# An RWKV time-mix and MLP layer on eight cores: G's rank product and mix taken in turn with the decay's products, steps reordered, and accumulating DMAs for the second unit's mixed tiles V, W, K and R

## The chip, the cores and the metric

The kernel runs on the 8 cores of one Trainium2 chip. Each core takes two of the 16 sequences and shares nothing with the others. The metric is the device time of the slowest core in microseconds (us). Below, PE is TensorE (its weight loads are PEld), DVE is VectorE, ACT is ScalarE, POOL is GpSimd and SP is the queue that issues plain DMAs.

## The reference

```python
xs = pad(x)[:, :-1];  xx = xs - x                        # x: layer-normed input, token shift
m = tanh((x + xx * maa_x) @ w1).reshape(B, T, 5, 32)     # five ranks of 32: w, k, v, r, g
mw, mk, mv, mr, mg = einsum('btfe,fec->fbtc', m, w2)     # (32 -> 256) each
xw, xk, xv, xr, xg = (x + xx * (maa_f + mf) for each f)
r, k, v, g = xr @ W_r, xk @ W_k, xv @ W_v, silu(xg @ W_g)
w = time_decay + tanh(xw @ decay_w1) @ decay_w2          # 256 -> 64 -> 256
# scan over tokens, 16 heads of 16: y = r (S + u k v);  S = S * exp(-exp(w)) + k v
y = group_norm(y) * gamma + beta
time_mix = (y * g) @ W_o
mlp = xn + 0.5 * (silu(ln(xn) @ fc1 + b1) @ fc2 + b2)    # 256 -> 1024 -> 256, weights int - 128, scaled
out = x + time_mix + mlp
```

## The kernel before

A core's 1024 tokens are four units of 256 (0 to 3, a sequence is two units). Channels lie on partitions, 128 at a time in two halves, so most tiles are [128, 2, 256]. All data is fp32. The five engines run five programs that are written out by hand and meet in semaphores; each engine takes its own list strictly in order. PSUM is a ring of seven banks: `tiles()` lists every tile that PE fills in PE's order, a tile's bank is its place in that list modulo 7, and `bank_free` makes PE wait until the tile seven places earlier has been drained by ACT or DVE. An eighth bank holds `y_ps`.

A unit n goes through these steps. `xn_turn` transposes the normed tokens; `shift` (DVE) makes `xx`, `mix_rank` makes `xxx`. `rank(n)` on PE multiplies by w1: 128 columns for W, K, V and R (tile "w1") and 32 columns for G (tile "w1g"); `rank` on ACT takes the tanh of both into `m_sb`. `mixes(n)` are four products of 32 rows, one in each quarter of PE's rows; `mix_g(n)` is a fifth that reads rows 0 to 31. `mix` (ACT) evicts each with its bias, `scale_mix` (DVE) multiplies by `xx`, and then x is added: in units 0 and 1 by DVE (`add_early`), in units 2 and 3 by a DMA that adds into SBUF, issued by POOL (`add_xn`). `project` multiplies V, K, R and G by 256x256 weights. `decay_rank` (64 columns), a tanh, `decay_out` (64 rows) and two Exps make the decay. `levels` (DVE, 12 instructions) prepares keys and queries for blocks of 8 tokens, `scores`, `inside_first` and `inside_last` do the work inside a block; `keys_by_token`, `values_by_token`, `rises` (128 small records of 32x32), `odd_rises` (ACT), `even_rises` and `scan` (DVE) make the state at each block; `times_r` (DVE, four per unit) multiplies it by r, `sum_y` (PE, four column tiles of 32) sums it. `group_norm` and `gate` finish y. `mlp_in` is fc1 in three passes per tile (hi and lo parts), `output` is fc2 (`output_mlp`) and then W_o (`output_mix`).

In the loop over s = 1, 2 unit n = s + 1 is started, unit s is scanned and unit q = s - 1 is finished. The first pass of it also has `scale_fc2`, one DVE instruction that must be done before the first `output_mlp`. Before the loop, DVE runs `moments(2)` (statistics of units 2 and 3, whose x is the last load of the first group) ahead of all of unit 0's `scale_mix`. At the end, PE runs `group_rstd(2)` and then `output_mlp(2, 0)`.

Of the kernel before, what the change touches and what calls it, by code (L numbers as in the profile page):

```python
# [51 lines left out]
RANKS = ["w1", "w1g"]  # L52
MIXES = ["mv", "mw", "mk", "mr", "mg"]
# [8 lines left out]
def tiles():  # L62
# [5 lines left out]
    order = of(0, "xn", *RANKS) + of(1, "xn") + of(0, *MIXES[:-1], *SCALES, "v", "td", "mg", "k", "dw", "r")  # L68
    order += of(1, *RANKS) + of(0, "g") + of(1, *MIXES) + of(2, "xn") + of(0, *SCORES, "kt", "vt", "z")
    order += of(1, "v", "td") + of(0, *RISES) + of(1, "k", "dw", "r", "g") + of(2, *RANKS)  # L70
    order += of(0, *FCS) + of(1, "z", *SCORES)
    for s in range(1, last):
        n, q = s + 1, s - 1
        order += of(s, "kt", "vt") + of(n, *MIXES[:-1]) + of(s, FCS[0]) + of(n, "mg") + of(q, "var") + of(s, *RISES)
        order += of(s, *FCS[1:3])
        if n < last:
            order += of(n + 1, "xn")
        order += of(s, FCS[3]) + of(n, "v", "td", "k") + of(q, "rstd") + of(n, "dw", "r", "g") + of(q, *OUTS) + of(n, "z")
        if n < last:
            order += of(n + 1, *RANKS)  # L80
        order += of(n, *SCORES)
# [26 lines left out]
def time_mix_and_mlp(nc, x, vectors, time_maa_w1, time_maa_w2, decay_w1, decay_w2, w_proj, w_o,  # L108
                     fc1_q, fc1_s, fc2_q, fc2_s, fc2_b, out):
    ctx = ExitStack()  # L110
    with ctx:
# [10 lines left out]
        w2g_sb = sb("w2g_sb", [TM, C])  # L122
# [33 lines left out]
        xx = sb("xx", [P, CT, TU])  # L156
        xxx = sb("xxx", [P, CT, TU])
        mixed = [sb(f"mixed{f}", [P, CT, TU]) for f in range(MIX)]
        m_sb = sb("m_sb", [P, 2, TU])
        tdh = sb("tdh", [TD, TU])  # L160
# [86 lines left out]
        mix_added = [sem(f"mix_added{f}") for f in range(MIX)]  # L247
# [75 lines left out]
        def mixed_up(eng, n, f):  # L323

            if n < 2:
                eng.wait_ge(mix_ready, n * COUNT + order(f))
            else:
                eng.wait_ge(mix_added[f], (n - 1) * 16)
# [4 lines left out]
        def _(sp):  # L333
# [13 lines left out]
            with nc.allow_non_contiguous_dma(reason="weights, once"):  # L347
# [4 lines left out]
                sp.dma_start(w2g_sb[:], time_maa_w2[HALF_RANK]).then_inc(rank_loaded, 16)  # L352
# [35 lines left out]
        def _(pool):  # L388
# [61 lines left out]
            for n in range(2, UNITS):  # L450
                for f in MIX_ORDER:
                    add_xn(n, f)

        @block.tensor
        def _(pe):
# [33 lines left out]
            def rank(n):  # L489
                pe.wait_ge(xxx_ready, n + 1)  # L490
                for name, cols in zip(RANKS, (slice(0, P), slice(P, MIX * TM))):
                    fill(name, n, sum_of(half(0), [(w1_sb[:, c, cols], xxx[:, c]) for c in range(CT)]))

            def mixes(n):
# [4 lines left out]
                for a in range(CT):  # L499
                    for f in MIX_ORDER[:-1]:  # L500
                        rank_rows = slice(TM * f, TM * f + TM)
                        last = nc.tensor.matmul(bank(TILE_OF[f], n)[:, half(a)], w2_sb[rank_rows, a * P:(a + 1) * P],  # L502
                                                m_sb[rank_rows, 0], start=True, stop=True)
# [3 lines left out]
            def mix_g(n):  # L507
                drained(pe, "w1g", n)
                fill("mg", n, [p for a in range(CT) for p in sum_of(half(a), [
                    (w2g_sb[:, a * P:(a + 1) * P], m_sb[0:TM, 1])])])  # L510

            def decay_rank(n):
# [3 lines left out]
                fill("td", n, sum_of(half(0), [(dw1_sb[:, c], mixed[W_][:, c]) for c in range(CT)]))  # L516

            def decay_out(n):
                drained(pe, "td", n)
                fill("dw", n, [p for a in range(CT) for p in sum_of(half(a), [(dw2_sb[:, half_w(a)], tdh[:])])])  # L520
# [12 lines left out]
            def spread_scales():  # L533
# [3 lines left out]
                for k, name in enumerate(SCALES):  # L537
# [172 lines left out]
            mix_g(1)  # L710
# [19 lines left out]
            mlp_in(0, 6)  # L730
            z_turn(1)
            scores(1)
            sum_y(0, 2)
            for s in range(1, UNITS - 1):
# [23 lines left out]
                sum_y(s, 2)  # L758
                project(n, G_, "g")
                output(q, 0)  # L760
# [15 lines left out]
            mlp_in(u, 6)  # L776
            group_rstd(u - 1)
            output_mlp(u - 1, 0)
# [15 lines left out]
        def _(act):  # L794
# [46 lines left out]
            def rank(n):  # L841
                if n > 0:
                    act.wait_ge(tile_filled, after("mg", n - 1))
                for k, rows in enumerate((P, TM)):
                    filled(RANKS[k], n)
                    activation(m_sb[0:rows, k], pair(RANKS[k], n)[0:rows, 0], ACT.Tanh).then_inc(act_drained, 1)
# [8 lines left out]
            def decay_rank(n):  # L855
                filled("td", n)
                activation(tdh[:], pair("td", n)[0:TD, 0], ACT.Tanh).then_inc(act_drained, 1)
# [140 lines left out]
            decays(0)  # L998
            receptances(0)

            rank(1)
            gates(0)
            for f in MIX_ORDER:
# [12 lines left out]
            decays(1)  # L1016
            receptances(1)
            gates(1)
            second_norm(1)
            rank(2)  # L1020
            for f in range(0, FT, 2):
                mlp_silu(0, f)
# [5 lines left out]
            for s in range(1, UNITS - 1):  # L1028
# [8 lines left out]
                mix(n, G_)  # L1037
# [11 lines left out]
                decays(n)  # L1049
                receptances(n)  # L1050
                gates(n)
# [3 lines left out]
                residual(q)  # L1055
                squares(s)
# [449 lines left out]
```

## Time and profile before

| | |
|---|---|
| three timed runs | median 206.8 us (206.58 to 207.29) |
| the profiled execution | 205.77 us; the span of its slowest core, 7, is 204.0 us (cores 201.6 to 204.0) |
| PE, DVE, ACT, POOL busy on core 7 | 181.5, 155.1, 115.4, 27.6 us |
| granted TensorE clock, mean of core 7 | 0.941 |

Times of rows are us from the start of the span on core 7. A row of a timeline gives start, duration, engine, line, operation, output<-input, and how many records it merges; in brackets stands how long the engine was idle before it and what ended that. A matmul in fp32 leaves two records with 256 columns each. In "128*64" the first number is the rows of the array in use and the second its columns.

### The profile page before, as it was taken

What the parts mean: (1) busy time and instruction counts of PE and PEld (TensorE: products, weight loads), DVE (VectorE), ACT (ScalarE), POOL (GpSimd) and SP (SyncE); (2) the same over time, 40 slices, a digit from 0 to 9 for tenths busy, and PEclk for the clock granted to TensorE, in tenths of its full rate; (3) what the DMA queues carried; (4) which work ended last, traced back from release to release, by engine and by line L of the source; (5) the groups of instructions that cost most, each with busy time, mean ns of one, the idle gap of its engine ahead of it and who ended that gap; (6) DMA issues with size and microseconds to landing.
All of it is one profiled execution on the core that took longest, in us unless ns stands there. A gap on an engine that the chain in (4) does not pass through costs nothing.

```text
span 204.0 us, 4056 instructions; the slowest of 8 cores (201.6 to 204.0 us)
## 1 busy us (share of the span) xinstructions
PE 181.5 (89%) x1610; PEld 134.5 (66%) x1610; DVE 155.1 (76%) x264; ACT 115.4 (57%) x233; POOL 27.6 (14%) x66
## 2 busy tenths in 40 slices
PE   7478699999799459999999998999999993999993
PEld 6342567577577136896677777967778792866872
DVE  3462999999999497999999397899862899941512
ACT  2345278899962807888770559679523779200100
POOL 3562830000000000560000005600000000000000
PEclk9997599999999966999999999699999998599999
DMA  4899800000000000294000102940000100000101
GB/s 126 198 305 289 282 6 2 2 0 3 0 3 0 0 3 0 33 162 68 0 2 3 51 2 32 161 71 0 0 3 11 40 3 0 3 0 0 56 0 51
DMA packets 8837, 10.05 MB, mean 49 GB/s; under 512 B 913, under 2 KB 8433, under 8 KB 8689
## 3 DMA queue, kind: packets, MB, share of 16 engines
q1 hardware_dynamic: 6098, 7.17, 11.9%
q0 software_dynamic: 2720, 2.62, 9.0%
q8 instruction: 13, 0.21, 0.4%
q14 instruction: 6, 0.05, 0.1%
HBM read 6.12 MB, written 1.05 MB: 35 GB/s over the span
## 4 chain that ended last, share of the span: by engine, by line
PE 39%; DVE 8%; ACT 7%; issue 2%; DVEq 0%
PE ring L648 15%; PE ring L461 8%; PE y_ps L619 4%; DVE z_buf L1294 4%; PE ring L654 4%; PE ring L550 2%; PE ring L591 2%; ACT vx L908 2%; ACT mixed L852 1%; DVE start L1284 1%; ACT y L967 1%; DVE fc_sb L1140 1%; PE ring L574 1%; PE ring L683 1%; ACT start L924 1%
## 5 line engine op out<-in xcount | busy, mean ns | idle before, releaser
L1294 DVE TENSOR_TENSOR z_buf<-start,rk 128x2048 f32<-128x2048 f32 x16 | 35.8, 2287 | 2.4 <-PE y_ps L619 2.3
L648 PE MATMUL ring<-fc_sb,y 128*128 128x256 f32 x128 | 31.9, 406 | 0.4 <-DVE fc_sb L1140 0.4
L648 PEld LDWEIGHTS ring<-fc_sb,y 128*128 128x128 f32 x128 | 25.8, 205 | 5.4 <-issue 1.6
L433 POOL DMA_DIRECT2D mixed<-xnT x10 | 12.5, 2157 | 90.8 <-DVE mixed L1171 90.8
L619 PE MATMUL y_ps<-z_buf,gather 128*32 128x256 f32 x256 | 18.3, 413 | 5.0 <-DVE z_buf L1294 5.0
L461 PE MATMUL ring<-hT_hi,fc_hi 128*128 128x256 f32 x64 | 19.6, 307 | 0.0
L461 PE MATMUL ring<-hT_lo,fc_hi 128*128 128x256 f32 x64 | 18.5, 290 | 0.0
L461 PE MATMUL ring<-hT_hi,fc_lo 128*128 128x256 f32 x64 | 18.5, 289 | 0.0
L967 ACT ACTIVATE y<-ring,vec 128x256 f32<-128x256 f32 x32 | 13.4, 490 | 7.5 <-PE ring L461 7.5
L852 ACT ACTIVATE mixed<-ring,vec 128x256 f32<-128x256 f32 x40 | 15.5, 504 | 1.6 <-PE ring L502 0.9
L619 PEld LDWEIGHTS y_ps<-z_buf,gather 128*32 128x32 f32 x256 | 7.2, 115 | 13.4 <-DVE z_buf L1294 6.5
L1171 DVE TENSOR_TENSOR mixed<-mixed,xx 128x512 f32<-128x512 f32 x20 | 13.5, 685 | 1.3 <-ACT mixed L852 1.0
L461 PEld LDWEIGHTS ring<-hT_hi,fc_hi 128*128 128x128 f32 x64 | 12.7, 198 | 2.7 <-issue 1.9
L461 PEld LDWEIGHTS ring<-hT_lo,fc_hi 128*128 128x128 f32 x64 | 12.6, 198 | 0.0
L461 PEld LDWEIGHTS ring<-hT_hi,fc_lo 128*128 128x128 f32 x64 | 12.6, 197 | 0.0
L806 ACT ACTIVATE xn_tok<-x_sb,ln 128x256 f32<-128x256 f32 x8 | 4.4, 593 | 12.7 <-POOL ln L422 12.7
L461 PE MATMUL ring<-mixed,wv_sb 128*128 128x256 f32 x32 | 9.2, 438 | 2.4 <-DVE mixed L1176 2.4
L908 ACT ACTIVATE vx<-ring,here 128x512 f32<-128x512 f32 x16 | 9.8, 710 | 1.7 <-PE ring L574 1.7
L461 PEld LDWEIGHTS ring<-mixed,wv_sb 128*128 128x128 f32 x32 | 6.8, 224 | 5.1 <-DVE mixed L1176 3.9
L1284 DVE TENSOR_TENSOR_SCAN start<-grow,start 128x1056 f32<-128x1056 f32 x4 | 9.4, 2358 | 0.4
L1275 DVE SCALAR_TENSOR_TENSOR start<-ring,parity,start 128x128 f32<-128x128 f32 x32 | 8.6, 343 | 1.0 <-ACT start L924 0.9
L461 PE MATMUL ring<-mixed,wg_sb 128*128 128x256 f32 x32 | 7.9, 391 | 1.4 <-DVE start L1275 1.4
(148 smaller groups left out, 361.8 us busy)
## 6 DMA issues: line engine op xcount, KB each, us to landing
mixed<-xnT POOLq DMA_DIRECT2D x10, 256.0 KB, 6.4
y<-fc_q SPq DMA_DIRECT2D x1, 1024.0 KB, 8.6
fc_sb<-fc_q SPq DMA_DIRECT2D x1, 1024.0 KB, 11.0
sc<-fc_s SPq DMA_DIRECT2D x1, 1024.0 KB, 10.7
out<-resid SPq DMA_DIRECT2D x3, 256.0 KB, 2.2
x_sb<-x SPq DMA_DIRECT2D x2, 256.0 KB, 3.4
x_sb<-x SPq DMA_DIRECT2D x1, 512.0 KB, 11.0
wv_sb<-W_v SPq DMA_DIRECT2D x1, 256.0 KB, 5.1
```

The costliest lines, as they stand in the source:

```text
L433: nc.gpsimd.dma_start(mixed[f][:, :, :], xnT[:, :, tok(n, 1)], accum_op=ALU.add).then_inc(mix_added[f], 16)
L461: last = nc.tensor.matmul(ring[0:rows, AT[name, u] % RING, part], w, m, start=start, stop=stop)
L619: last = nc.tensor.matmul(y_ps[rows, g // 2], gather[:, k], z[:, i * 2 + lo, a], start=(k == 0), stop=(k == STRIPES - 1))
L648: nc.tensor.matmul(out, y1[q % 2][:, f, t * P:(t + 1) * P], fc2_sb[:, f], start=(f == 0), stop=False)
L654: last = nc.tensor.matmul(out, y_sb[q % 2][:, c, t * P:(t + 1) * P], wo_sb[:, c], start=False, stop=(c == CT - 1))
L852: last = activation(mixed[f][:, a], pair(TILE_OF[f], n)[:, a], ACT.Identity, bias=vec[:, k:k + 1])
L908: last = activation(vx[:, i].rearrange("p t c -> p (t c)"), bank("vt", u), ACT.Copy, scale=here[:, i:i + 1])
L967: last = activation(y1[u % 2][:, f + k], pair(f"fc{f}", u)[:, k], ACT.Silu, bias=vec[:, FC1B + f + k:FC1B + f + k + 1])
L1171: tt(m, m, xx[:, :, :], ALU.mult).then_inc(mix_scaled, 1)
L1275: last = nc.vector.scalar_tensor_tensor(s, own[:, :, t], parity[:, 0:1], s, ALU.mult, ALU.add)
L1284: nc.vector.tensor_tensor_scan(s, grow[:, :, :].rearrange("p l i -> p (l i)"), s, 0.0, ALU.mult, ALU.add).then_inc(scan_done, 1)
L1294: tt(z_of(u, g)[:, :, :, :], start[:, g * lanes:(g + 1) * lanes, 0:BLOCKS].unsqueeze(3).to_broadcast([P, lanes, BLOCKS, STEP]), rk[u % 2][ ...
```

## The change

G's rank product loses its own tile "w1g". Its weights are the 32 columns behind the decay's 64, so its result goes to partitions 64 to 95 of tile "td", by matmuls issued in turn with the decay's. One tanh of 96 partitions makes both, and G's second weights `w2g_sb` lie on partitions 64 to 95, so that `decay_out` issues the decay's (64 rows) and G's (32 rows) products in turn, into the banks "dw" and "mg". G is therefore mixed later: ACT's `mix(n, G_)` follows `decays(n)`. G's x is now added by DVE in all units (`g_mixed`), and V, W, K and R of unit 1 get theirs from POOL's DMAs. `xx` has two buffers. The order of steps changes on all engines.

```diff
-    order = of(0, "xn", *RANKS) + of(1, "xn") + of(0, *MIXES[:-1], *SCALES, "v", "td", "mg", "k", "dw", "r")
+    order = of(0, "xn", "w1", *MIXES, *SCALES[:2], "v", "td") + of(1, "xn") + of(0, *SCALES[2:], "k", "dw", "mg", "r")
...
-        order += of(s, "kt", "vt") + of(n, *MIXES[:-1]) + of(s, FCS[0]) + of(n, "mg") + of(q, "var") + of(s, *RISES)
-        order += of(s, *FCS[1:3])
+        order += of(s, "kt", "vt") + of(n, *MIXES) + of(s, FCS[0]) + of(q, "var") + of(s, *FCS[1:3], *RISES)
...
 # gpsimd
-            for n in range(2, UNITS):
-                for f in MIX_ORDER:
+            for n in range(1, UNITS):
+                for f in MIX_ORDER[:-1]:
                     add_xn(n, f)
 # tensor
             def decay_rank(n):
...
+                for c in range(CT):
+                    nc.tensor.matmul(to[0:TD], dw1_sb[:, c], mixed[W_][:, c], start=(c == 0), stop=(c == CT - 1))
+                    last = nc.tensor.matmul(to[TD:TD + TM], w1_sb[:, c, P:MIX * TM], xxx[:, c],
+                                            start=(c == 0), stop=(c == CT - 1))
+                last.then_inc(tile_filled, 1)
             def decay_out(n):
...
+                for a in range(CT):
+                    decay = nc.tensor.matmul(bank("dw", n)[:, half(a)], dw2_sb[:, half_w(a)], tdh[0:TD],
+                                             start=True, stop=True)
+                    if a == CT - 1:
+                        decay.then_inc(tile_filled, 1)
+                    last = nc.tensor.matmul(bank("mg", n)[:, half(a)], w2g_sb[TD:TD + TM, half_w(a)], tdh[TD:TD + TM],
+                                            start=True, stop=True)
+                last.then_inc(tile_filled, 1)
...
             rank(0)
-            xn_turn(1)
             mixes(0)
-            spread_scales()
+            spread_scales(0, 2)
             project(0, V_, "v")
             decay_rank(0)
-            mix_g(0)
+            xn_turn(1)
+            spread_scales(2, 4)
...
             project(1, R_, "r")
-            project(1, G_, "g")
-            rank(2)
             mlp_in(0, 0)
             mlp_in(0, 2)
+            project(1, G_, "g")
             sum_y(0, 0)
...
                 mixes(n)
                 mlp_in(s, 0)
-                mix_g(n)
                 group_var(q)
-                rises(s)
                 mlp_in(s, 2)
                 mlp_in(s, 4)
+                rises(s)
...
                 sum_y(s, 2)
+                output(q, 0)
                 project(n, G_, "g")
-                output(q, 0)
                 sum_y(s, 3)
...
+            output_mlp(u - 1, 0)
             group_rstd(u - 1)
-            output_mlp(u - 1, 0)
             sum_y(u, 0)
 # scalar
             xn(0)
-            normalise(1)
             act.wait_ge(rank_loaded, RANK_LOADS * 16)
             rank(0)
-            xn(1)
             for f in MIX_ORDER[:-1]:
                 mix(0, f)
-            normalise(2)
+            normalise(1)
             values(0)
             decay_rank(0)
-            mix(0, G_)
+            xn(1)
...
             decays(0)
+            mix(0, G_)
             receptances(0)
+            normalise(2)
             rank(1)
             gates(0)
...
                 decays(n)
+                mix(n, G_)
                 receptances(n)
-                gates(n)
...
                 residual(q)
+                gates(n)
 # vector
             centre_wv()
-            moments(2)
             for f in MIX_ORDER[:-1]:
                 scale_mix(0, f)
                 add_early(0, f)
-            scale_fc1()
+            scale_fc1(0, 2)
+            scale_fc1(2, 4)
+            shift(1)
+            mix_rank(1)
             scale_mix(0, G_)
             add_early(0, G_)
-            shift(1)
-            mix_rank(1)
+            moments(2)
             split_fc1()
...
             scan(0)
+            scale_mix(1, G_)
+            add_early(1, G_)
             times_r(0, 0)
             times_r(0, 1)
+            shift(2)
+            mix_rank(2)
             levels(1)
-            split_z(1)
             times_r(0, 2)
             times_r(0, GROUPS - 1)
+            split_z(1)
...
                 inverse(q)
-                scale_mix(n, G_)
                 even_rises(s)
                 scan(s)
...
                 gate(q)
+                scale_mix(n, G_)
+                add_early(n, G_)
                 carry_over(s + 1)
                 if s == 1:
                     scale_fc2()
...
             times_r(u, 1)
+            times_r(u, 2)
             group_norm(q)
             gate(q)
-            times_r(u, 2)
             times_r(u, 3)
```

## Rows read from the trace of the kernel before

**Rows 1.** The page: the granted clock in 40 slices of the span, in tenths.

```profile
PEclk9997599999999966999999999699999998599999
```

**Rows 2.** The chain that ended last: start, duration, engine, tile, line.

```profile
91.55 5.80 DVE z_buf L1294 x3
...
102.15 2.22 DVE fc_sb L1140
...
104.61 3.69 PE ring L648 x16
...
172.49 0.43 ACT rstd_wide L949
...
173.65 5.97 PE ring L648 x16
...
182.55 3.45 PE ring L648 x16
```

**Rows 3.** Timeline of the first 34 us, units 0 and 1.

```profile
10.37 2.08 PE L461 MATMUL ring<-xxx,w_sb 128*128 128x256 f32 x8 [1.13 <-DVE xxx L1164]
...
13.66 0.62 ACT L846 ACTIVATE m_sb<-ring 128x256 f32<-128x256 f32 x2
...
15.55 3.03 ACT L852 ACTIVATE mixed<-ring,vec 128x256 f32<-128x256 f32 x8 [0.46 <-PE ring L502]
...
18.85 1.41 DVE L1085 BATCH_NORM_STATS2 x_stats<-x_sb 128x6 f32<-128x256 f32 x4 [5.40 <-DMA x_sb<-x]
...
22.05 3.44 PE L461 MATMUL ring<-mixed,wv_sb 128*128 128x256 f32 x8 [2.45 <-DVE mixed L1176]
...
23.42 1.09 ACT L806 ACTIVATE xn_tok<-x_sb,ln 128x256 f32<-128x256 f32 x2 [4.83 <-POOL ln L422]
...
31.32 2.28 DVE L1135 TENSOR_TENSOR fc_lo<-y,fc_hi 128x2048 fp32r<-128x2048 f32 x1
...
33.56 0.65 DVE L1186 TENSOR_TENSOR e<-e,rk 128x512 f32<-128x512 f32 x1
```

**Rows 4.** Timeline where unit 1 is projected and unit 0's first times_r stands.

```profile
42.69 1.97 PE L461 MATMUL ring<-mixed,wv_sb 128*128 128x256 f32 x8
...
57.72 4.49 DVE L1294 TENSOR_TENSOR z_buf<-start,rk 128x2048 f32<-128x2048 f32 x2
```

**Rows 5.** PE's timeline where the array's form changes between groups.

```profile
82.51 1.13 PE L461 MATMUL ring<-m_sb,w2g_sb 32*128 32x256 f32 x4
83.57 1.06 PE L632 MATMUL ring<-head_mean,y_sq 128*128 128x16 f32 x8
...
93.05 1.08 PE L461 MATMUL ring<-mixed,dw_sb 128*64 128x256 f32 x4
94.06 1.07 PE L619 MATMUL y_ps<-z_buf,gather 128*32 128x256 f32 x16
95.06 1.99 PE L461 MATMUL ring<-mixed,wk_sb 128*128 128x256 f32 x8
...
114.96 2.01 PE L461 MATMUL ring<-xxx,w_sb 128*128 128x256 f32 x8
116.90 2.16 PE L550 MATMUL ring<-e,head_ones 128*64 128x256 f32 x16
```

**Rows 6.** POOL's adds: issue of unit 2's five, and time to landing of all ten.

```profile
83.70 6.35 POOL L433 DMA_DIRECT2D mixed<-xnT  x5 [56.15 <-DVE mixed L1171]
...
DMA to landing us min/median/max: 4.5/6.4/8.8
```

**Rows 7.** Busy time of each engine in two stretches around PE's longest wait.

```profile
67.50:73.45 5.95, 1.00 (x6) 0.12 (x2) 3.40 (x5) 2.98 (x7) 0.00 (x0) 0.95 0.00 0
73.45:80.90 7.45, 7.45 (x61) 4.46 (x61) 6.20 (x9) 3.17 (x6) 0.00 (x0) 0.59 0.01 2
```

**Rows 8.** The list of waits: who waited for whom, total, times, longest.

```profile
DVE hT_lo L1121 <- ACT hT_hi L837: 6.5, 3, 2.5
...
PE ring L641 <- ACT rstd_wide L949: 3.5, 1, 3.5
```

More of the change, by code:

```diff
@@ L246, in time_mix_and_mlp @@
         mix_ready = sem("mix_ready")
-        mix_added = [sem(f"mix_added{f}") for f in range(MIX)]
+        g_mixed = sem("g_mixed")
+        mix_added = [sem(f"mix_added{f}") for f in range(MIX - 1)]
         decay_ready = sem("decay_ready")
@@ L490, in rank @@
                 pe.wait_ge(xxx_ready, n + 1)
-                for name, cols in zip(RANKS, (slice(0, P), slice(P, MIX * TM))):
-                    fill(name, n, sum_of(half(0), [(w1_sb[:, c, cols], xxx[:, c]) for c in range(CT)]))
+                fill("w1", n, sum_of(half(0), [(w1_sb[:, c, 0:P], xxx[:, c]) for c in range(CT)]))
             def mixes(n):
@@ L502, in mixes @@
                         last = nc.tensor.matmul(bank(TILE_OF[f], n)[:, half(a)], w2_sb[rank_rows, a * P:(a + 1) * P],
-                                                m_sb[rank_rows, 0], start=True, stop=True)
+                                                m_sb[rank_rows], start=True, stop=True)
                         if a == CT - 1:
                             last.then_inc(tile_filled, 1)
[L507 to L510, printed above, removed]
             def decay_rank(n):
@@ L515, in decay_rank @@
                     pe.wait_ge(decay_loaded, 32)
[L516 removed]
+                bank_free(pe, AT["td", n])
+                to = bank("td", n)[:, half(0)]
+                for c in range(CT):
[3 more added lines that the diff above has]
+                last.then_inc(tile_filled, 1)
             def decay_out(n):
                 drained(pe, "td", n)
[L520 removed]
+                bank_free(pe, AT["dw", n])
+                bank_free(pe, AT["mg", n])
+                for a in range(CT):
[6 more added lines that the diff above has]
+                last.then_inc(tile_filled, 1)
             def project(n, f, name):
@@ L531, in project, with spread_scales @@
                     (w[:, c, half_w(a)], mixed[f][:, c]) for c in range(CT)])])
-            def spread_scales():
+            def spread_scales(first, last):
                 pe.wait_ge(scales_loaded, 16)
                 pe.wait_ge(consts_ready, 1)
-                for k, name in enumerate(SCALES):
+                for k in range(first, last):
+                    name = SCALES[k]
                     fill(name, 0, [(slice(0, BANK), ones_row[:], sc1_row[:, k * BANK:(k + 1) * BANK], True, True)])
@@ L730, in _ @@
             mlp_in(0, 6)
+            rank(2)
             z_turn(1)
@@ L841, in rank @@
             def rank(n):
+                filled("w1", n)
                 if n > 0:
[L843 to L846, printed above, removed]
+                    act.wait_ge(tile_filled, after(MIXES[-1], n - 1))
+                activation(m_sb[:], bank("w1", n)[:, 0:TU], ACT.Tanh).then_inc(act_drained, 1)
             def mix(n, f):
@@ L856, in decay_rank @@
                 filled("td", n)
-                activation(tdh[:], pair("td", n)[0:TD, 0], ACT.Tanh).then_inc(act_drained, 1)
+                activation(tdh[:], bank("td", n)[0:TD + TM, 0:TU], ACT.Tanh).then_inc(act_drained, 1)
             def decays(n):
@@ L1016, in _ @@
             decays(1)
+            mix(1, G_)
             receptances(1)
+            second_norm(1)
+            mlp_silu(0, 0)
+            mlp_silu(0, 2)
             gates(1)
-            second_norm(1)
+            mlp_silu(0, 4)
+            mlp_silu(0, 6)
             rank(2)
-            for f in range(0, FT, 2):
-                mlp_silu(0, f)
             normalise(3)
@@ L1121, in split_z, with scale_fc1 @@
                 tt(hT_lo[:, :, :], hT[:, :, :], hT_hi[:, :, :].bitcast(F32), ALU.subtract).then_inc(z_split, 1)
-            def scale_fc1():
+            def scale_fc1(first, last):
                 dve.wait_ge(fc1_loaded, 16)
-                for k, name in enumerate(SCALES):
+                for k in range(first, last):
+                    name = SCALES[k]
                     dve.wait_ge(tile_filled, after(name, 0))
@@ L1388, in _ @@
             scale_mix(1, V_)
-            add_early(1, V_)
             scale_mix(1, W_)
-            add_early(1, W_)
             inside_first(0)
-            for f in MIX_ORDER[2:]:
+            for f in MIX_ORDER[2:-1]:
                 scale_mix(1, f)
-                add_early(1, f)
             split_z(0)
-            shift(2)
-            mix_rank(2)
             inside_last(0)
```

48 lines of the change are left out of this document (24 added, 24 removed).

## The prediction

> **What bounds the kernel now.** I began with the page. PE is busy 181.5 us of 204.0 (the table above), and its clock is near full except in a few slices [rows 1]. The reader is to see from this that PE is the densest engine, and that it was slowed after its pauses. The chain of waits then says where PE itself is late [rows 2]: from 91.55 to 104.4 the chain lies on DVE (unit 1's times_r, then scale_fc2), from 104.61 to about 160 mostly on PE, and near 172 on ACT, after which a group of 16 records takes 5.97 us where the same group later takes 3.45. Third, the timeline. At the start DVE stands 5.40 us for the last part of x, with mixed tiles ready from 16.3, and PE's first projection begins at 22.05 [rows 3]. Last the stretches and the waits: in 67.50 to 73.45 PE works 1.00 us, and the 7.45 us behind it are at a mean clock of 0.59, between the levels 1.2 and 2.4 GHz [rows 7]; PE also waits 3.5 us for the tail's rstd [rows 8]. So there are three pauses at which an order can gain, and outside of them a gain on PE counts only where DVE's chain isn't the later one.
>
> **What a change of the array's form costs.** This decides the headline part. Sixteen records of one form take 3.45 us, 0.216 each, so four take 0.86 [rows 2]. Four records of form 128*64 last from 93.05 to the next start at 94.06, 1.01 us; four of 32*128 last 1.06 [rows 5]. So each new form costs 0.15 to 0.20 us. Column tiles of one form do overlap: sum_y's 16 records take 1.00 us, not 3.45 [rows 5]. No row has two forms that alternate on parts of the array which don't touch. Bounds: if they overlap, G's rank product (0.98 us, about half of a rank group, 114.96 to 116.90) and its mix (1.06, and 0.2 as group_var needs no new form) vanish behind the decay's, -2.2 us of PE a unit. If every alternation is paid, decay_rank holds 8 records and four changes, 8 x 0.216 + 4 x 0.13 (0.15 with 64 columns of weights to load, a little less with 32) = 2.25 us, +1.25 over now, and decay_out 8 x 0.216 + 4 x 0.20 = 2.5, +1.45: against the 2.2 removed, +0.5 us a unit. I take the second for the forecast, since every change of form in the trace was paid in full, also after a group that used only half of the columns.
> The Trainium skill (TensorEngine Tiling (Array Packing), Tiling Modes) says that changing the tiling mode, and not just the tile, drains TensorE; by that rule this part costs +0.5 us a unit. Another page of it (TensorE: Matmul & The Clock Gate, Packing small matmuls) lets tiles of other row groups run together, and by that it would give 2.2. Rows 5 agree with the first as far as they go.
>
> **The change step by step.** I follow checkpoints; the first number is with overlap, the second (after a slash) without.
> *Start.* Tanh waits only for w1 (half of the rank group that starts at 10.37), so 11.5 instead of 13.66; mixes and ACT's evictions move up 2.3 us, and DVE, free at 13.4 after centre_wv, has V scaled and added by 15.35: PE projects V at 15.4 and not 22.05 [rows 3]. PE then has V 1.9, decay_rank 1.0/2.25, xn 0.5, two scales 1.9, K 1.9, decay_out 1.05/2.5. But this lead is handed back. mix(0, G) now waits behind fc1_hi, keys and decays on ACT (about 1.9, 1.2, 1.5, then 0.84 of its own, from the last scale at 22.0/23.3) and ends at 27.4/28.7; DVE stands for it, adds G by 28.8/30.1, and only then takes moments(2) (1.8 us) and split_fc1 (2.28). levels(0) starts at 32.9/34.2; it was 33.56 [rows 3]. Behind moments(2) stand POOL's statistics and ACT's normalise(2), 4.6 us after its start as now (18.85 to 23.42 [rows 3]): 33.4/34.7, and rank(1), gates(0) and the four mixes of unit 1 queue behind it. PE idles some 4 us for mixes(1).
> *Unit 1's adds.* DVE loses four adds of 0.69 (gain 2.8). V is scaled at 39.2/40.5, and a first landing in a burst is near the lower end, 4.5 to 6.4 us [rows 6]; I take 5.5. POOL is free by 37.5/38.8. PE projects V(1) at 45.1/46.4 (42.69 [rows 4]), W lands 1.1 later, rises(0) end at 49.9/52.4. DVE's scan would end 3 us early, but scale_mix(1, G) stands ahead of times_r and waits for K's projection, decay_out, the Exps with a table load and mix G: times_r(0, 0) at **58.2/60.6** (57.72 [rows 4]). A lag here holds up everything on DVE.
> *To the loop.* Moving split_z behind times_r takes off its 2.55 us wait (the longest of [rows 8]), shift and mix_rank add 1.55 there: inside_first(1) at 75.3/77.7, 0.4 early / 2.0 late. y_out no longer waits 1.2 for sum_y. rises(1) stand behind two mlp_in (+2.9, less G's 1.3). They, the odd and even rises and the scan bring times_r(1, 0) to **90.6/93.0** (91.55 [rows 2]). ACT's silu(2) and silu(4) stand behind odd_rises, and mlp_in(1, 6) needs their banks: PE waits 3 us, mostly under the scan.
> *First output.* From there 8.9 (times_r), 1.76 (norm, gate), new 1.37 (scale and add G), 0.1, 2.25 (scale_fc2): PE's output_mlp(0, 0) starts at **104.9/107.3** (104.61 [rows 2]). project G, which lay in the shade of this wait, now follows it: +1.85, less 0.98 for the rank product. scores(2) is 1.2/3.6 late. In s = 2 that lag passes through inside_first, mixes and the late rises to sum_y(2, 0): 137.6/140.0 against 136.5, and without overlap decay_out adds 1.45: scores(3) **1.0/4.9 late**. The two DMAs for G that POOL drops free nothing that anyone waits for.
> *Tail.* output_mlp(2, 0) fills the 3.5 us wait [rows 8] and is done at full clock (3.45 for 5.97 [rows 2]). sum_y(3, 0) and (3, 1) follow when z is there; the next wait is for gate, now 2.3 us later behind times_r(3, 2), about 3.1 us of PE. At the end of sum_y(3, 3) 3.3 us are won.
> *Sum.* Against the profiled execution's own span of 204.0: +4.9 - 3.3 = 205.6 without overlap, +1.0 - 3.3 = 201.7 with it. Around the span lie 1.8 us (205.77), and the median of the runs is 1.0 above that execution, so the time is 2.8 over the span: 208.4, or 204.5.
>
> **Rivals.**
> *Overlap works, and the rest is as above (0.28): 204.5.* For it: same-form tiles do overlap [rows 5], and the banks differ. Against: each form change was paid. This is the case on the other side; it is decided where the second of two alternating matmuls starts: within some 0.05 us of the first, and it is true; it needs at least three quarters of the 3.9 us between the sums to be faster at all.
> *Overlap works but pauses cost clock (0.18): 207.9.* PE has new pauses of about 4 us ahead of mixes(1) and V(1), 3.8 ahead of output(0, 0), and 3.1 in the tail. Pauses of 5.0 and 3.5 us were followed by 1.2 GHz [rows 2, 7], where 5.97 - 3.45 = 2.5 us were lost. Two of these at 1.7 on the chain give 204.5 + 3.4. Without overlap the same adds up to 3.4 to the forecast.
> *The parts cancel (0.13): 206.8.* No overlap, but DMAs land after 4.5, and waits that I chained at the start are covered by each other: 1.6 us less.
> *The forecast, no overlap (0.41): 208.4*, own range 207.2 to 211.8.
>
> **How the numbers follow.** Faster by over 0.3% (0.6 us), about what a measurement can tell from no change, holds the first rival and a small part of the others: 0.31. Within it 0.14, slower 0.55. The range starts a little under the first rival, at 203.6, and ends at 211.8, the forecast with its clock losses; under 2 in 10 lie outside.
>
> **What would show it.** In decay_rank and decay_out: starts of alternating records, and the groups' lengths (1.0 and 1.1, or 2.2 and 2.5). DVE's wait for mix(0, G) of about 4 us; ACT's wait in normalise(2) to 33 or more; V(1) at 45 to 46; times_r(0, 0) and (1, 0); PE's wait for scale_fc2; output_mlp(2, 0) without a wait ahead of it and a wait of 3 us for gate. Wrong it is if forms overlap, if PE's clock stays full in all pauses, or if a chain that I laid through ACT is shorter.

## The result: 4.75% slower, 8.3 us above the forecast

Timed again beside the kernel before (206.79 us, 206.58 to 207.29), the changed kernel takes 216.68 us (median of 4 runs, 215.83 to 217.64). The ratio is 1.0475 with a 95% interval of 1.040 to 1.055. The forecast said slower, 208.4, with a range up to 211.8: the sign held, the size did not.

In some executions two or more cores of a die run at a visibly lower clock than the rest (and in one of c4 two cores took 905 us); such cores are left out of all that follows, and where too few whole runs were free of it, no ratio is given but only the mean span of the undisturbed cores. That mean is 212.5 us for the changed kernel, and for the kernel before 202.5 to 203.4 in the four comparisons, so a difference of under 1 us between kernels of different comparisons shows nothing.

The page of the changed kernel, its slowest core 6: span, PE's busy time, and PE's busy share and granted clock in 40 slices, which answer to [rows 1].

```profile
span 215.7 us, 4049 instructions; the slowest of 8 cores (209.9 to 215.7 us)
PE 188.0 (87%) x1610; PEld 135.1 (63%) x1610; DVE 153.7 (71%) x262; ACT 115.0 (53%) x229; POOL 36.7 (17%) x68
...
PE   7479997197999959959997999969999999779993
...
PEclk9995889679999997996999999999999999958999
```

DVE and ACT work no longer than before, PE 6.5 us more (188.0 for 181.5) and POOL 9.1, and the span has grown by 11.7: much of the growth is waiting, and part of PE's goes with a lower clock (0.929 for 0.941). The timeline of the start shows the same steps as [rows 3] and [rows 4], now on core 6: V(0) and K(0) (the projections of unit 0), DVE's wait for mix(0, G), moments(2), levels(0), normalise(2), the mixes and V(1), and DVE's wait ahead of times_r(0, 0).

```profile
15.96 3.78 PE L463 MATMUL ring<-mixed,wv_sb 128*128 128x256 f32 x8 [0.66 <-DVE mixed L1190]
...
25.48 3.66 PE L463 MATMUL ring<-mixed,wk_sb 128*128 128x256 f32 x8
...
33.32 0.69 DVE L1185 TENSOR_TENSOR mixed<-mixed,xx 128x512 f32<-128x512 f32 x1 [5.53 <-ACT mixed L863]
...
34.66 1.40 DVE L1098 BATCH_NORM_STATS2 x_stats<-x_sb 128x6 f32<-128x256 f32 x4
...
38.60 0.66 DVE L1200 TENSOR_TENSOR e<-e,rk 128x512 f32<-128x512 f32 x1
...
40.82 1.10 ACT L818 ACTIVATE xn_tok<-x_sb,ln 128x256 f32<-128x256 f32 x2 [6.62 <-POOL ln L424]
...
42.23 2.09 PE L503 MATMUL ring<-m_sb,w_sb 32*128 32x256 f32 x16 [5.45 <-ACT m_sb L857]
...
51.06 1.99 PE L463 MATMUL ring<-mixed,wv_sb 128*128 128x256 f32 x8 [1.39 <-DMA mixed<-xnT]
...
64.01 0.69 DVE L1185 TENSOR_TENSOR mixed<-mixed,xx 128x512 f32<-128x512 f32 x1 [1.82 <-ACT mixed L863]
...
65.35 2.28 DVE L1308 TENSOR_TENSOR z_buf<-start,rk 128x2048 f32<-128x2048 f32 x1
```

V(0) starts 6 us earlier, about as forecast, and the lead is handed back along a chain of three waits: DVE stands 5.53 us for ACT, ACT 6.62 for POOL, PE 5.45 for ACT. V and K run at about half the clock on this core (3.78 and 3.66 us where 1.99 is the full-clock length). Two cores, 0 and 5, had the full clock in the whole of the first 34 us; on core 0 the same wait of DVE, and levels(0), are

```profile
28.34 0.69 DVE L1185 TENSOR_TENSOR mixed<-mixed,xx 128x512 f32<-128x512 f32 x1 [3.86 <-ACT mixed L863]
...
33.62 0.65 DVE L1200 TENSOR_TENSOR e<-e,rk 128x512 f32<-128x512 f32 x1
```

PE's timeline in decay_rank(1) and decay_out(1): do alternating forms overlap?

```profile
52.99 0.65 PE L516 MATMUL ring<-mixed,dw_sb 128*64 128x256 f32 x2
53.56 0.62 PE L517 MATMUL ring<-xxx,w_sb 128*32 128x256 f32 x2
...
55.24 1.90 PE L605 MATMUL ring<-vx,kt_sb 32*32 32x128 f32 x128
...
58.99 0.70 PE L527 MATMUL ring<-tdh,dw_sb 64*128 64x256 f32 x2
59.62 0.69 PE L531 MATMUL ring<-tdh,w2g_sb 32*128 32x256 f32 x2
...
61.49 1.99 PE L463 MATMUL ring<-mixed,wr_sb 128*128 128x256 f32 x8
```

They do not. The second form starts 0.57 and 0.63 us after the first, and the groups last 2.25 us (52.99 to 55.24) and 2.50 (58.99 to 61.49), the two figures of the forecast.

The timeline up to the first output, the stretch of 91.55 to 104.61 in [rows 2]: times_r(1, 0), G's scale, scale_fc2, output_mlp(0, 0).

```profile
97.82 2.29 DVE L1308 TENSOR_TENSOR z_buf<-start,rk 128x2048 f32<-128x2048 f32 x1
...
110.50 0.69 DVE L1185 TENSOR_TENSOR mixed<-mixed,xx 128x512 f32<-128x512 f32 x1 [2.08 <-ACT mixed L863]
...
111.88 2.25 DVE L1154 SCALAR_TENSOR_TENSOR fc_sb<-fc_sb,sc 128x2048 f32<-128x2048 int32 x1
...
114.39 3.69 PE L662 MATMUL ring<-fc_sb,y 128*128 128x256 f32 x16 [1.64 <-DVE fc_sb L1154]
```

16.6 us, where the kernel before needs 13.1: DVE stands 2.08 us for mix(2, G) with scale_fc2 queued behind it.

The tail on PE, which answers to 172.49 to 182.55 in [rows 2]:

```profile
181.00 3.62 PE L662 MATMUL ring<-fc_sb,y 128*128 128x256 f32 x16
184.70 0.44 PE L655 MATMUL ring<-ident,rstd_wide 128*128 128x128 f32 x2
185.07 2.29 PE L633 MATMUL y_ps<-z_buf,gather 128*32 128x256 f32 x32
190.19 2.07 PE L668 MATMUL ring<-wo_sb,y_sb 128*128 128x256 f32 x4 [2.83 <-DVE y_sb L1355]
192.06 5.64 PE L662 MATMUL ring<-fc_sb,y 128*128 128x256 f32 x16
```

The wait for rstd is gone; a wait of 2.83 us for gate has come, and the 16 matmuls behind it take 5.64 us in place of 3.62. Not on every core: behind the same wait core 2 of the changed kernel stayed at full clock, and so did core 6 of the kernel before behind its wait for rstd. Core 2 of the changed kernel, then core 6 of the kernel before:

```profile
187.32 1.13 PE L668 MATMUL ring<-wo_sb,y_sb 128*128 128x256 f32 x4 [2.83 <-DVE y_sb L1355]
188.29 3.62 PE L662 MATMUL ring<-fc_sb,y 128*128 128x256 f32 x16
```

```profile
174.03 0.44 PE L641 MATMUL ring<-ident,rstd_wide 128*128 128x128 f32 x2 [3.53 <-ACT rstd_wide L949]
174.31 3.62 PE L648 MATMUL ring<-fc_sb,y 128*128 128x256 f32 x16
```

Starts of the same steps, each the median over the 8 cores of the profiled execution, against the forecast without overlap:

```
                      before   after   later by   forecast later by
times_r(0, 0)           58.9    62.5      3.6       2.9
times_r(1, 0)           92.5    94.8      2.3       1.45
output_mlp(0, 0)       105.7   111.4      5.7       2.7
scores(2)              118.0   124.4      6.4       3.6
times_r(2, 0)          134.2   141.5      7.3       3.5  (as sum_y(2, 0))
scores(3)              156.9   165.6      8.7       4.9
output_mlp(3, 0)       187.7   196.9      9.2       1.6
end of the span        202.9   212.2      9.3       1.6
```

So 7.7 us are missing on the median core: 0.7 up to times_r(0, 0), 2.15 from times_r(1, 0) to the first output, 1.0 from scores(2) to times_r(2, 0), 3.9 in the tail (+0.6 measured, -3.3 forecast), and the rest of the steps are right within 0.2 each. The remaining 0.6 of the 8.3 is that the slowest core lies further above the median core than before.

### The profile page after: what moved, and what is told of

It is laid out like the page before. It is cut to its first block and busy times, and to the rows that moved or that the text cites. A ratio compares the mean times of both kernels' runs of the same rounds, so it can differ in the third digit from the quotient of the medians.

```text
span 215.7 us, 4049 instructions; the slowest of 8 cores (209.9 to 215.7 us)
## 1 busy us (share of the span) xinstructions
PE 188.0 (87%) x1610; PEld 135.1 (63%) x1610; DVE 153.7 (71%) x262; ACT 115.0 (53%) x229; POOL 36.7 (17%) x68
## 5 line engine op out<-in xcount | busy, mean ns | idle before, releaser
L662 PE MATMUL ring<-fc_sb,y 128*128 128x256 f32 x128 | 31.4, 402 | 1.6 <-DVE fc_sb L1154 1.6
L435 POOL DMA_DIRECT2D mixed<-xnT x12 | 14.9, 1803 | 78.7 <-DVE mixed L1185 78.7
L1185 DVE TENSOR_TENSOR mixed<-mixed,xx 128x512 f32<-128x512 f32 x20 | 13.5, 694 | 11.0 <-ACT mixed L863 10.9
L633 PE MATMUL y_ps<-z_buf,gather 128*32 128x256 f32 x256 | 17.6, 389 | 2.1 <-DVE z_buf L1308 2.0
L978 ACT ACTIVATE y<-ring,vec 128x256 f32<-128x256 f32 x32 | 13.1, 501 | 4.6 <-PE ring L463 4.6
L463 PEld LDWEIGHTS ring<-hT_hi,fc_hi 128*128 128x128 f32 x64 | 12.1, 189 | 4.8 <-ACT y L978 3.3
L463 PE MATMUL ring<-mixed,wv_sb 128*128 128x256 f32 x32 | 11.0, 504 | 3.8 <-ACT y L978 1.7
L668 PE MATMUL ring<-wo_sb,y_sb 128*128 128x256 f32 x32 | 9.3, 422 | 3.4 <-DVE y_sb L1355 2.8
L463 PEld LDWEIGHTS ring<-mixed,wv_sb 128*128 128x128 f32 x32 | 7.9, 259 | 6.4 <-issue 1.9
L503 PE MATMUL ring<-m_sb,w_sb 32*128 32x256 f32 x64 | 5.5, 467 | 6.0 <-ACT m_sb L857 6.0
L935 ACT ACTIVATE start<-ring,parity 128x256 f32<-128x256 f32 x16 | 6.6, 507 | 7.1 <-PE ring L605 7.1
## 6 DMA issues: line engine op xcount, KB each, us to landing
fc_sb<-fc_q SPq DMA_DIRECT2D x1, 1024.0 KB, 11.7
x_sb<-x SPq DMA_DIRECT2D x1, 512.0 KB, 12.9
```

The costliest lines, as they stand in the source:

```text
L435: nc.gpsimd.dma_start(mixed[f][:, :, :], xnT[:, :, tok(n, 1)], accum_op=ALU.add).then_inc(mix_added[f], 16)
L463: last = nc.tensor.matmul(ring[0:rows, AT[name, u] % RING, part], w, m, start=start, stop=stop)
L633: last = nc.tensor.matmul(y_ps[rows, g // 2], gather[:, k], z[:, i * 2 + lo, a], start=(k == 0), stop=(k == STRIPES - 1))
L662: nc.tensor.matmul(out, y1[q % 2][:, f, t * P:(t + 1) * P], fc2_sb[:, f], start=(f == 0), stop=False)
L668: last = nc.tensor.matmul(out, y_sb[q % 2][:, c, t * P:(t + 1) * P], wo_sb[:, c], start=False, stop=(c == CT - 1))
L935: activation(risen(r), bank(RISES[r], u)[:, TU:].rearrange("p (l t i) -> p l t i", t=TT, i=HERE), ACT.Copy, scale=parity[:, 1:2]).then_inc ...
```

## The experiments

Fourteen kernels were timed. An "interval" below is taken on each undisturbed core between the two starts, and then the median over these cores.

**x1_grouped: two form changes instead of four in each group.** decay_out has the same edit.

```diff
                 for c in range(CT):
                     nc.tensor.matmul(to[0:TD], dw1_sb[:, c], mixed[W_][:, c], ...)
+                for c in range(CT):
                     last = nc.tensor.matmul(to[TD:TD + TM], w1_sb[:, c, P:MIX * TM], xxx[:, c], ...)
```

> The changed kernel, with decay_rank and decay_out issuing the decay's two products first and then G's two, so that the array's form changes twice in a group and not four times. If each change of form is what costs (theory F), decay_rank goes from 2.25 to about 2.0 us and decay_out from 2.50 to 2.1, and the time from 216.7 to some 215. If only the work of G's products and the order of steps count (theory O), the groups keep 2.2 and 2.5 and the time stays within 0.5 us of 216.7.

PE's timeline of this kernel (core 6), the same two groups:

```profile
51.79 1.08 PE L516 MATMUL ring<-mixed,dw_sb 128*64 128x256 f32 x4
52.80 1.05 PE L518 MATMUL ring<-xxx,w_sb 128*32 128x256 f32 x4
53.78 1.90 PE L607 MATMUL ring<-vx,kt_sb 32*32 32x128 f32 x128
...
57.53 1.13 PE L528 MATMUL ring<-tdh,dw_sb 64*128 64x256 f32 x4
58.59 1.13 PE L533 MATMUL ring<-tdh,w2g_sb 32*128 32x256 f32 x4
59.65 1.99 PE L463 MATMUL ring<-mixed,wr_sb 128*128 128x256 f32 x8
```

The groups take 1.99 and 2.12 us, 0.26 and 0.38 less for two changes fewer: 0.13 and 0.19 us a change. The undisturbed cores average 210.5 us, 2.0 under the changed kernel; of that the interval from times_r(2, 0) to scores(3) gives 0.4 and the tail, which has the clock in it, 1.2. Taking the products in turn costs 0.64 us per unit more than this, and is no gain.

**x2b_same_form: zeros make the forms equal.** G's weights are widened with zeros, so that its tile of the array has the form of decay's. The result is the same. (An earlier form of the edit, x2_same_form, in which POOL wrote the zeros, gave no result.)

```diff
-        w1_sb = sb("w1_sb", [P, CT, MIX * TM])
+        w1_sb = sb("w1_sb", [P, CT, P + TD])
-        w2g_sb = sb("w2g_sb", [TD + TM, C])
+        w2g_sb = sb("w2g_sb", [P, C])
...
+            nc.vector.memset(w1_sb[:, :, MIX * TM:], 0.0)
+            nc.vector.memset(w2g_sb[TD + TM:P], 0.0)
...
-                    last = nc.tensor.matmul(to[TD:TD + TM], w1_sb[:, c, P:MIX * TM], xxx[:, c],
+                    last = nc.tensor.matmul(to[TD:P], w1_sb[:, c, P:P + TD], xxx[:, c],
...
-                    last = nc.tensor.matmul(bank("mg", n)[:, half(a)], w2g_sb[TD:TD + TM, half_w(a)], tdh[TD:TD + TM],
+                    last = nc.tensor.matmul(bank("mg", n)[:, half(a)], w2g_sb[TD:P, half_w(a)], tdh[TD:P],
```

> The changed kernel with zeros that widen G's side of the rank product to 64 columns of weights and its mix to 64 rows, so that in each group decay's and G's matmuls are of one form (128*64 and 64*128) on parts of the array that don't touch, still in turn. Theory that only a change of the form is paid (2.25 and 2.50 us now): decay_rank takes 1.0 to 1.2 us, decay_out 1.1 to 1.3, 2.3 to 2.7 us a unit less; on the path of the first output and of scores(2) and (3) some 1.2 to 2.5 each, and the time 210 to 213. Rival, in turn never overlaps, whatever the form: both groups take 1.7 to 2.0 us, 0.3 to 0.7 less each, and the time is 215 to 216.

PE's timeline on core 4:

```profile
49.09 0.43 PE L516 MATMUL ring<-mixed,dw_sb 128*64 128x256 f32 x1
49.09 0.43 PE L517 MATMUL ring<-xxx,w_sb 128*64 128x256 f32 x1
49.35 0.38 PE L516 MATMUL ring<-mixed,dw_sb 128*64 128x256 f32 x1
49.36 0.38 PE L517 MATMUL ring<-xxx,w_sb 128*64 128x256 f32 x1
...
50.10 1.91 PE L605 MATMUL ring<-vx,kt_sb 32*32 32x128 f32 x128
...
53.86 0.48 PE L527 MATMUL ring<-tdh,dw_sb 64*128 64x256 f32 x1
53.87 0.48 PE L531 MATMUL ring<-tdh,w2g_sb 64*128 64x256 f32 x1
...
54.92 1.99 PE L463 MATMUL ring<-mixed,wr_sb 128*128 128x256 f32 x8
```

Now the pairs start within 0.01 us of each other, and the groups last 1.01 and 1.06 us: G's products are free, though half of what they multiply by is zeros. The cost in the changed kernel is therefore the unequal form, not the turn. The undisturbed cores (20 in four executions) average 207.3 us, 5.1 under the changed kernel; from times_r(1, 0) to the first output it is 14.6 us instead of 16.5, and from times_r(2, 0) to scores(3) 22.7 instead of 24.1.

**x3_moments: moments(2) and split_fc1 ahead of G's scale in unit 0.**

```diff
+            moments(2)
+            split_fc1()
             scale_mix(0, G_)
             add_early(0, G_)
-            moments(2)
-            split_fc1()
```

> The changed kernel with moments(2) and split_fc1 ahead of scale_mix(0, G) on DVE, in the 5.5 us in which DVE waits for mix(0, G). Theory O (the start's order is what is lost): levels(0) starts 3.5 to 4 us earlier, normalise(2) and mixes(1) some 5, and the time falls by 3 to 4.5 us to 212 to 213.5. Theory F alone: the gain at the start is swallowed by the next wait for decay_out, and the time falls by under 1.5.

Ratio to before 1.0241 (1.0144 to 1.0338), undisturbed cores 207.8, 4.6 under the changed kernel. On the median core levels(0) starts 3.1 us earlier, V(1) and times_r(0, 0) 4.8, and the lead stays up to scores(3) (4.4). It is a loss as large as that of the forms, and one that the forecast had laid out and priced: DVE's wait for mix(0, G), with moments(2) behind it.

**x4_dve_adds: unit 1's V, W, K and R added by DVE again.**

```diff
             scale_mix(1, V_)
+            add_early(1, V_)
             scale_mix(1, W_)
+            add_early(1, W_)
...
                 scale_mix(1, f)
+                add_early(1, f)
```

> The changed kernel with unit 1's V, W, K and R added by DVE as before, and not by DMAs. If the DMAs are a cause, PE's wait of 1.4 us for V(1) goes and the time falls by 1 to 2 us. If they are covered (DVE has waits of 2.7, 1.3 and 1.8 us there that take up its four adds), the time stays within 0.7 us of 216.7.

Ratio 1.0321 (1.0223 to 1.0419), undisturbed cores 209.4, 3.1 under. But times_r(1, 0) starts only 0.7 us earlier; most of the rest arises in the tail: five cores take 15.8 us there from times_r(3, 0) to output_mlp(3, 0), as core 2 of the changed kernel did. In this kernel the price of the DMAs can't be told from the clock; it is asked again below.

**x5_fc2_first: scale_fc2 ahead of G's scale in the loop.**

```diff
-                scale_mix(n, G_)
-                add_early(n, G_)
                 carry_over(s + 1)
                 if s == 1:
                     scale_fc2()
+                scale_mix(n, G_)
+                add_early(n, G_)
```

> The changed kernel with carry_over and scale_fc2 ahead of scale_mix and add_early for G on DVE. Theory that DVE's wait for ACT's mix(2, G) (2.1 us) and the scale and add behind it (1.4) stand on the path to the first output: output_mlp(0, 0) starts 3 to 3.5 us earlier after times_r(1, 0), at most 13.2 us behind it instead of 16.6, and the time falls by 2 to 3.5, to 213 to 214.5. Rival, PE is late there by itself (project G and rank(2)) and G's tile becomes late for it: the start moves by less than 1 us and the time by less than 1.

Ratio 1.0371 (1.0249 to 1.0492), undisturbed cores 209.7, 2.7 under. The interval from times_r(1, 0) to the first output falls from 16.5 to 14.8 us, not to the 13.2 expected. PE's timeline (core 0) says why:

```profile
109.39 1.99 PE L463 MATMUL ring<-mixed,wr_sb 128*128 128x256 f32 x8
111.32 1.07 PE L633 MATMUL y_ps<-z_buf,gather 128*32 128x256 f32 x16
112.32 3.72 PE L662 MATMUL ring<-fc_sb,y 128*128 128x256 f32 x16
```

No wait stands ahead of the output any more; DVE had been ready at 110.3. PE itself is the bound there, with the two groups of 2.25 and 2.50 us among its work. Two limits lay within 2 us of each other, DVE's and PE's, and the change had raised both.

**x6_tail_back and x7_tail_filled: the tail's order undone, and the tail's order completed.** The second keeps output_mlp(2, 0) ahead of group_rstd and also covers the wait for gate, by output_mlp(2, 1):

```diff
 # tensor, x6 only
+            group_rstd(u - 1)
             output_mlp(u - 1, 0)
-            group_rstd(u - 1)
 # tensor, x7 only
             sum_y(u, 0)
             sum_y(u, 1)
-            output_mix(u - 1, 0)
             output_mlp(u - 1, 1)
+            output_mix(u - 1, 0)
 # vector, both
-            times_r(u, 2)
             group_norm(q)
             gate(q)
+            times_r(u, 2)
```

> The changed kernel with the tail in its order of before: group_rstd ahead of output_mlp(2, 0), times_r(3, 2) behind gate. Theory that the clock took what the new order gives (a new wait of about 2.8 us for gate with 16 matmuls at 1.2 GHz behind it instead of the wait of 3.5 for rstd with the same behind it): the time is the same within 0.6 us, 216 to 217. The forecast's step (3.3 us won in the tail): 219.5 to 220.

> The changed kernel with only its tail in the order that was 5 us faster on the kernel before: output_mlp(2, 0), group_rstd, sum_y(3, 0), (3, 1), output_mlp(2, 1), then output_mix(2, 0), and times_r(3, 2) behind gate. Theory that the changed tail gains nothing because its wait moved to gate and the clock fell behind it: with that wait covered the stretch from times_r(3, 0) to the last output_mlp falls from 18.7 us to about 13, and the time by 4 to 6, to 211 to 213. Rival, the tail of the changed kernel is bound by DVE's and ACT's chain, whatever PE does: less than 1.5 us, 215 to 217.

Undone, the time is 215.95 and 215.96 us, and the undisturbed cores average 211.6: the new order had gained nothing. Completed, the ratio is 1.0193 (1.0149 to 1.0238), 211.4 us, 5.3 under. Engine busy times, clock and DMA in two stretches of the tail (busy in PE, PEld, DVE, ACT, POOL, then the granted clock), changed kernel first (core 6), then the completed tail (core 0):

```profile
178.70:191.60 12.90, 9.83 (x74) 7.36 (x73) 12.74 (x12) 7.91 (x17) 0.00 (x0) 0.91 0.01 1
191.60:197.50 5.90, 5.90 (x18) 4.63 (x16) 0.74 (x1) 0.00 (x0) 0.00 (x0) 0.61 0.00 0
```

```profile
178.70:191.60 12.90, 12.66 (x91) 10.03 (x91) 12.74 (x12) 8.05 (x17) 0.00 (x0) 1.00 0.01 1
191.60:197.50 5.90, 5.90 (x52) 4.23 (x51) 4.12 (x8) 0.82 (x3) 0.00 (x0) 1.00 0.00 1
```

In the second stretch PE is fully busy for 5.90 us in both, at a clock of 0.61 and of 1.00. It holds 18 records and 52, but 32 of the 52 are sum_y's, which overlap; what the clock costs is read from groups of one kind, 5.64 us for 16 records against 3.62. From times_r(3, 0) to output_mlp(3, 0) the median core takes 17.7 us before, 18.7 changed, 17.7 undone and 12.9 completed, 12.9 on every undisturbed core. That is a wait and the clock behind it, together about 5 us, and an order that covers one of two waits and opens another brought none of it.

**b1_tail_filled: the same on the kernel before.** PE's tail there becomes output_mlp(2, 0), group_rstd(2), sum_y(3, 0), sum_y(3, 1), output_mlp(2, 1), output_mix(2, 0).

> The kernel before with PE's tail in another order: output_mlp(2, 0), group_rstd, sum_y(3, 0), sum_y(3, 1), output_mlp(2, 1), output_mix(2, 0), then sum_y(3, 2) and so on, DVE's tail as before. Theory that a wait costs its length and then the clock of the 16 matmuls behind it (5.97 for 3.45 us): with both waits covered by output_mlp the time falls by 2.5 to 5 us, to 202 to 204.5. Rival, the tail is bound by gate, times_r and what follows them on DVE and ACT, and PE's place in it is free: less than 1 us, 206 to 207.

Undisturbed cores 198.2 us for 202.7 of the kernel before on the same chip, 4.5 less, and the interval is again 12.9 us. This order is worth about as much without any of the other changes.

**c2_orders and c1_orders_form: all mended at once.** c2 is the changed kernel with the edits of x3, x5 and x7; c1 has the zeros of x2b as well.

> The changed kernel with three orders mended at once: moments(2) and split_fc1 ahead of G's scale in unit 0, carry_over and scale_fc2 ahead of G's scale in the loop, and the filled tail. Theory that the places add up (4.3 us at the start, 2 to 3 ahead of the first output, 5 in the tail): 204 to 207, about the time of the kernel before; the rest above it is the price of the forms and of the clock. Rival, the pauses only move, as the tail's did: 208 to 212.

> The same three orders, and G's products widened with zeros to the form of decay's, so that both groups overlap. Theory that each of the two groups then takes about 1.25 to 1.4 us less, and is on the path ahead of times_r(0, 0), of the first output and of scores(3): 2.5 to 4.5 us under the run with the orders alone, 200 to 204, faster than the kernel before. Rival, the groups lie in the shade of DVE once the orders are mended: less than 1 us under it.

c2: 204.4 us, ratio 0.9858 (0.9805 to 0.9912). c1: 199.0 us, ratio 0.9582 (0.9527 to 0.9637), undisturbed cores 195.2 for 200.6. The places nearly add up: c2's undisturbed cores come to 200.6 us, 11.8 under the changed kernel, where 4.6, 2.7 and 5.3 were seen singly. The equal forms give 5.4 us more, somewhat above the 2.5 to 4.5 expected. On the median core c1 is ahead of c2 by 1.8 us at times_r(0, 0), 4.3 at the first output and 5.7 at scores(3), so each of the three places named has its share.

**c3_rises_early: PE's rises(s) directly behind group_var again,** ahead of mlp_in(s, 2) and (s, 4), on top of c1.

> The run before this one (orders and equal forms) with PE's rises(s) again directly behind group_var, ahead of mlp_in(s, 2) and (s, 4), as in the kernel before. Theory that DVE's wait for ACT's start (2.4 us, with rises filled late) is on the path to times_r(1, 0) and times_r(2, 0): 2 to 5 us less, 197 to 201. Rival, PE is the bound there by then (mlp_in waits for silu's banks, and the outputs for PE): less than 1 us.

Ratio 0.9578 (0.9535 to 0.9621), 198.6 us: the same as c1. The undisturbed cores average 193.7 for 195.2. The interval from scores(2) to times_r(2, 0) falls from 17.1 us to 15.8, near the 1.6 that the forecast had added for late rises in s = 1. On the median core of the profiled execution the first output comes 3.9 us earlier and the end 3.4, but the cores lie further apart (189.9 to 196.8 us) and the slowest core keeps nothing of it.

**c4_dve_adds and c5_times_first: two parts that were still open,** each on top of c1. c4 is the edit of x4, c5 is

```diff
+            times_r(0, 0)
             scale_mix(1, G_)
             add_early(1, G_)
-            times_r(0, 0)
```

> The run with the three orders mended and equal forms (199.0 us, 0.958 of before), with unit 1's V, W, K and R added by DVE again instead of by accumulating DMAs. Theory that the landing (DVE's scale to PE's projection 5 us) costs V(1) more than DVE's four adds do: V(1) starts 1 to 2 us earlier, but times_r(0, 0), which waits for ACT's mix(1, G) behind K and decay_out, comes less than 1 us earlier or later, and the time is 198 to 200, the same as with the DMAs. The forecast's step (DVE gains 2.8 us by the DMAs): 201 to 202.

> The same run with times_r(0, 0) ahead of scale_mix(1, G) and add_early(1, G) on DVE. Theory that DVE's wait of 1.8 us for ACT's mix(1, G) is on the path at this place: times_r(0, 0) starts 3 us earlier, times_r(1, 0) 1.5 to 2, and the time is 197 to 197.8, 1.3 to 2 less. Rival, G's tile then comes 1 us late for PE's projection, and scores(1) and the levels wait for z and PE: less than 0.7 us.

c4: 197.8 us, ratio 0.9553 (0.9517 to 0.9590), against 0.9582 with the DMAs. The intervals overlap, so no loss or gain is proved in the time; but V(1) starts 1.7 us earlier on the median core and times_r(1, 0) 1.2. No gain from the 2.8 us of DVE that the DMAs save is seen. c5: 197.0 us, ratio 0.9528 (0.9499 to 0.9558), undisturbed cores 192.9, 2.2 under c1, of which 0.5 may be the chip (the kernel before averages 202.5 beside c5 and 203.1 beside c1). times_r(0, 0) starts 3.5 us earlier and times_r(1, 0) 2.2, so the wait for mix(1, G), with G's scale and add behind it, was on the path.

**c6_both: c3 and c5 together.**

> times_r(0, 0) ahead of G's scale in unit 1, and rises(s) directly behind group_var in the loop. Rises early alone took the median over cores of the start of the first output from 101.4 to 96.3 us, yet the time by only 0.5. Theory that the places add up where nothing else waits: 195.5 to 197.5. Rival, the clock takes it: PE has more idle time in all, falls to 1.2 GHz at more places, and the time stays at 198 to 199.

195.05 us (194.72 to 195.16), ratio 0.9438 (0.9403 to 0.9472), the fastest of all: 5.6% under the kernel before. The interval lies below c5's, so here, with times_r(0, 0) first, the early rises are worth 1.9 us, where on top of c1 alone they showed nothing. (The median start of c3's first output is 97.5 us, not the 96.3 of the expectation.) Its page (core 6):

```profile
span 193.3 us, 4051 instructions; the slowest of 8 cores (187.6 to 193.3 us)
PE 174.9 (90%) x1610; PEld 130.8 (68%) x1610; DVE 153.8 (80%) x264; ACT 115.0 (59%) x229; POOL 34.6 (18%) x68
```

PE is busy 13.1 us less than in the changed kernel for the same 1610 records.

## Why the forecast had the sign and missed the size

**The form of the array: right.** Alternating forms were paid in full, at the 2.25 and 2.50 us of the sum. x2b shows what the first rival lacked: with equal forms the groups take 1.01 and 1.06 us. The rule of the Trainium skill (TensorEngine Tiling (Array Packing), Tiling Modes), that changing the mode drains TensorE, agrees with this: 0.13 to 0.19 us a change in x1, on tiles that don't touch. Another page of the Trainium skill (TensorE: Matmul & The Clock Gate, Packing small matmuls) says that several matmuls on different tiles of the array run concurrently; x2b agrees with this, with both tiles of one form, and the changed kernel, with two forms, does not.

**The start: right in its chain, and short by the clock.** times_r(0, 0) came 3.6 us later on the median core for 2.9 forecast. The waits that it chained are all in the trace. On cores 0 and 5, at full clock, its times hold: DVE's wait is 3.86 us for "about 4", levels(0) at 33.6 and 33.8 for 34.2, V(1) at 46.0 and 46.2 for 46.4, times_r(0, 0) at 60.3 and 60.5 for 60.6. But it gave V and K of unit 0 1.9 us each, though the row it cited for V(0) had 3.44; on core 6 both ran at half the clock, levels(0) came at 38.6 and times_r(0, 0) at 65.35.

**The first output: the step "new 1.37 (scale and add G)" failed.** It counted DVE's work on G and not DVE's wait for it. mix(2, G) stands behind decay_out and the Exps on ACT, as in units 0 and 1, where the forecast did price this wait. Here it is 2.08 us with scale_fc2 behind it: 16.5 us for 13.1, where 14.3 was forecast. Without that wait (x5) the interval is 14.8, as PE is then the later one, and with equal forms alone (x2b) 14.6; only both edits together (c1) bring it to 13.5.

**Unit 2: "that lag passes through" failed.** Late rises were priced once, in s = 1 (+2.9 less 1.3), but they stand in s = 2 as well, where the sum has nothing for them; scores(2) to times_r(2, 0) took 17.1 us for 16.1, and 15.8 with early rises (c3). The term is 1.0 us.

**The tail: "3.3 us are won" failed, the largest miss, 3.9 us.** The order and the new wait for gate of about 3 us were forecast and are there (2.83). What was not carried into the sum is the clock: the forecast read that the group behind the wait for rstd ran 2.5 us too long, counted that loss as won back, and let the group behind the new wait of the same length run at full clock. Set like against like and nothing is won: where the group behind the wait ran at full clock the interval from times_r(3, 0) to output_mlp(3, 0) is 15.8 us on core 2 of the changed kernel and 16.0 on core 6 of the kernel before, and at the lower clock the medians are 18.7 and 17.7. The 3.3 came from a slow group on the one side (core 7, whose rows the forecast used, took 18.7) and a fast one on the other. x6 (no difference) and x7 (5.3 us less) fit this. The second rival had the mechanism, and the forecast wrote that it "adds up to 3.4" to its own case, yet took it into the range and not into the sum. Even with it the forecast would have ended at 211.8; the first output, the late rises and the start are most of the 4.9 us above that.

**The DMAs: "gain 2.8" was a gain off the path.** With DVE's adds back (c4, beside c1) V(1) starts 1.7 us earlier and times_r(1, 0) 1.2, and the time is the same within its interval.

**What stays open.** Why the stretches of lower clock fall on one core and not on another behind the same waits, at the start (none on cores 0 and 5 in the first 34 us) and in the tail (none on core 2), no run explains. The slowest core of the changed kernel, 6, is the one with the lowest mean clock, 0.929. That this is why the changed kernel's time scatters more than that of c6 (215.83 to 217.64 against 194.72 to 195.16) is not shown.

## What to carry to other kernels

In this kernel a wait of about 3 us on PE cost its own length and then, on most cores, 2 to 2.5 us on the 16 matmuls behind it, so an order that removes one wait must be judged by whether the next one is covered too, and a group behind a wait must be priced at the same clock on both sides of the sum. Small matmuls of different forms cost 0.13 to 0.19 us at each change here, even on parts of the array that don't touch; made equal with zeros they ran together. And where a step waits on a chain through another engine in one unit, it waits in every unit: price the same wait at each place where the order puts it, and look at what is queued behind it.

## What the hardware showed that was not expected

Widening a 32-column and a 32-row product with zeros to 64 made it cheaper, not dearer: the pair of groups went from 4.75 to 2.07 us. Weight loads of column tiles that share all 128 rows also went in pairs; in x2b PE's weight loads on core 4 are

```profile
49.09 0.13 PEld L516 LDWEIGHTS ring<-mixed,dw_sb 128*64 128x64 f32 x1 [0.50 <-DMA mixed<-xnT]
49.09 0.13 PEld L517 LDWEIGHTS ring<-xxx,w_sb 128*64 128x64 f32 x1
```
